# We and the lane numbers read from PSUM instead of SBUF in a graph layer's edge stage

### What does this kernel compute?

```python
def _gine_layer(x, src, dst, edge_attr, eps, We, be, W1, b1, gamma, beta, W2, b2):
    e = edge_attr @ We + be                   # edge_attr (20000, 1), We (1, 512)
    m = relu(x[src] + e)
    agg = segment_sum(m, dst, num_segments=x.shape[0])
    h = ((1.0 + eps) * x + agg) @ W1 + b1
    mu = mean(h, axis=0)
    var = mean(square(h - mu), axis=0)
    h = (h - mu) * rsqrt(var + BN_EPS) * gamma + beta
    return relu(relu(h) @ W2 + b2)
...
for l in range(4):
    x = _gine_layer(x, src, dst, edge_attr, ...)   # dst is sorted
```

### What was edited?

The row of We is copied by ScalarE once a layer into PSUM bank 7, and the lane numbers once by VectorE into bank 6; the sum and the comparison of every edge tile read them there. Edge sums have three banks instead of four, and so have the turned blocks and the dense products, whose bank now goes round over the layers. The sum on VectorE waits for ScalarE's copy and no longer for the load itself. The branch for unsorted edges, which these inputs do not take, is changed in the same manner.

```diff
-ACC = 4
+ACC = 3
 MISC = ACC
+NM = 3
+
+LANES, EDGE = 6, 7
...
+            def edge_row(l):
+                act.wait_ge(s_lwe, (l + 1) * 16)
+                nc.scalar.copy(ps[:, EDGE, :], web[:, :]).then_inc(s_row, 1)
             act.wait_ge(s_vec, 1)
+            edge_row(0)
             for l in range(L):
...
-                            turned_in(b, MISC + fill_of(b) % ACC).then_inc(s_ra, 1)
+                            turned_in(b, MISC + (l * FILLS + fill_of(b)) % NM).then_inc(s_ra, 1)
...
                 if l < L - 1:
+                    edge_row(l + 1)
                     for t in range(NT):
                         act.wait_ge(s_sg, HB + l * NT + t + 1)
...
+            chain(V.tensor_copy(ps[:, LANES, 0:P], lane[:, :]))
             for l in range(L):
-                dve.wait_ge(s_lwe, (l + 1) * 16)
+                dve.wait_ge(s_row, l + 1)
...
-                    V.tensor_scalar(oneh[:, g % RING, 0:n], lane[:, 0:n], dloc[:, SEQ[q]:SEQ[q] + 1], None,
+                    V.tensor_scalar(oneh[:, g % RING, 0:n], ps[:, LANES, 0:n], dloc[:, SEQ[q]:SEQ[q] + 1], None,
                                     ALU.is_equal).then_inc(s_y, 1)
...
-                    V.scalar_tensor_tensor(ring[:, k, :], web[:, :], wT[:, SEQ[q]:SEQ[q] + 1], ring[:, k, :],
+                    V.scalar_tensor_tensor(ring[:, k, :], ps[:, EDGE, :], wT[:, SEQ[q]:SEQ[q] + 1], ring[:, k, :],
                                            ALU.mult, ALU.add).then_inc(s_y, 1)
...
-                    if u < ACC:
-                        at_least(pe, s_rd, (l - 1) * NT + NT - ACC + u + 1)
+                    if u < NM:
+                        at_least(pe, s_rd, (l - 1) * NT + NT - NM + u + 1)
```

More of the change, by code:

```diff
@@ L294, in build @@
         s_g = [sem(f"gathered{k}") for k in range(RING)]
+        s_row = sem("We_in_psum")
         s_y = sem("messages_summed")
@@ L632, in _ @@
                                 act.wait_ge(s_tr, l * FILLS + fill_of(2 * g, c) + 1)
-                                biased(g, c, MISC + fill_of(2 * g, c) % ACC).then_inc(s_ra, 1)
+                                biased(g, c, MISC + (l * FILLS + fill_of(2 * g, c)) % NM).then_inc(s_ra, 1)
                 if l == 0:
@@ L644, in _ @@
                         act.wait_ge(s_ot[l], b + 1)
-                        turned_in(b, MISC + b % ACC).then_inc(s_or[l], 1)
+                        turned_in(b, MISC + b % NM).then_inc(s_or[l], 1)
                     for g in range(NG):
@@ L649, in _ @@
                             act.wait_ge(s_ot[l], u + 1)
-                            biased(g, c, MISC + u % ACC).then_inc(s_or[l], 1)
+                            biased(g, c, MISC + u % NM).then_inc(s_or[l], 1)
                 act.wait_ge(s_var, l + 1)
@@ L856, in _ @@
                                             ALU.add, ALU.is_equal).then_inc(s_oy[l], 1)
-                            V.scalar_tensor_tensor(ring[:, 0, :], web[:, :], wT[:, bass.ds(o, 1)], ring[:, 0, :],
+                            V.scalar_tensor_tensor(ring[:, 0, :], ps[:, EDGE, :], wT[:, bass.ds(o, 1)], ring[:, 0, :],
                                                    ALU.mult, ALU.add).then_inc(s_oy[l], 1)
@@ L890, in _ @@
                     dve.wait_ge(s_tr, l * FILLS + u + 1)
-                    V.tensor_tensor(xs[:, t, :], ps[:, MISC + u % ACC, :], b2b[:, :], ALU.add).then_inc(s_rd, 1)
+                    V.tensor_tensor(xs[:, t, :], ps[:, MISC + (l * FILLS + u) % NM, :], b2b[:, :], ALU.add).then_inc(s_rd, 1)
                     dve.wait_ge(s_rd, l * NT + t + 1)
@@ L1118, in freed @@
                 def freed(u):
-                    if u < ACC:
-                        at_least(pe, s_rd, (l - 1) * NT + NT - ACC + u + 1)
-                    elif u - ACC < FILL_ACT:
-                        pe.wait_ge(s_ra, l * FILL_ACT + u - ACC + 1)
+                    if u < NM:
+                        at_least(pe, s_rd, (l - 1) * NT + NT - NM + u + 1)
+                    elif u - NM < FILL_ACT:
+                        pe.wait_ge(s_ra, l * FILL_ACT + u - NM + 1)
                     else:
-                        pe.wait_ge(s_rd, l * NT + u - ACC - FILL_ACT + 1)
+                        pe.wait_ge(s_rd, l * NT + u - NM - FILL_ACT + 1)
                 for q in range(ET + TAIL):
@@ L1133, in _ @@
                             freed(fill_of(b))
-                            turn_in(b, MISC + fill_of(b) % ACC).then_inc(s_tr, 1)
+                            turn_in(b, MISC + (l * FILLS + fill_of(b)) % NM).then_inc(s_tr, 1)
                     for g in range(NG):
@@ L1141, in _ @@
                                 freed(fill_of(2 * g, c))
-                                product(g, c, MISC + fill_of(2 * g, c) % ACC).then_inc(s_tr, 1)
+                                product(g, c, MISC + (l * FILLS + fill_of(2 * g, c)) % NM).then_inc(s_tr, 1)
                 if l == 0:
@@ L1157, in _ @@
                     for b in range(NT):
-                        at_least(pe, s_or[l], b - ACC + 1)
-                        turn_in(b, MISC + b % ACC).then_inc(s_ot[l], 1)
+                        at_least(pe, s_or[l], b - NM + 1)
+                        turn_in(b, MISC + b % NM).then_inc(s_ot[l], 1)
                     pe.wait_ge(s_or[l], NT)
@@ L1163, in _ @@
                             u = NT + g * KC + c
-                            pe.wait_ge(s_or[l], u - ACC + 1)
-                            product(g, c, MISC + u % ACC).then_inc(s_ot[l], 1)
+                            pe.wait_ge(s_or[l], u - NM + 1)
+                            product(g, c, MISC + u % NM).then_inc(s_ot[l], 1)
                 warm()
@@ L1174, in _ @@
                     for k in range(KC):
-                        last = T.matmul(ps[:, MISC + u % ACC, :], h1T[:, k, t * P:(t + 1) * P], w2s[:, k, :],
+                        last = T.matmul(ps[:, MISC + (l * FILLS + u) % NM, :], h1T[:, k, t * P:(t + 1) * P], w2s[:, k, :],
                                          start=k == 0, stop=k == KC - 1)
```

### What did one profiled run look like?

The page is one execution under the profiler, slowest core; times in us unless marked ns, Lnnn a source line. Parts: engine busy times, 40 slices in busy tenths (PEclk is TensorE's granted clock), DMA queues, the critical chain, the costliest instruction groups (busy, mean ns, idle before and its releaser), DMA issues.

```text
span 1659.0 us, 15781 instructions
## 1 busy us (share of the span) xinstructions
PE 1442.0 (87%) x4757; PEld 617.9 (37%) x4757; DVE 876.3 (53%) x1943; ACT 620.8 (37%) x1080; POOL 813.0 (49%) x819
## 2 busy tenths in 40 slices
PE   1788889678888968888978888899999999999995
PEld 0133324212333512223431332246764555555542
DVE  5677773467776356777537777755722222222224
ACT  2455544244554334445424554441002222222220
POOL 4777770477776067777317777710141111111205
PEclk9999999899999989999999999999999999999998
DMA  7666662566665266666436666625617999999986
GB/s 257 185 188 189 187 188 72 171 186 188 185 185 157 83 198 188 187 185 188 132 117 189 185 188 186 190 99 190 223 33 249 354 357 359 364 359 353 358 289 198
DMA packets 166154, 345.85 MB, mean 208 GB/s; under 512 B 18154, under 2 KB 89070, under 8 KB 165316
## 3 DMA queue, kind: packets, MB, share of 16 engines
q0 software_dynamic: 57600, 186.58, 39.4%
q1 hardware_dynamic: 107188, 155.83, 26.7%
q10 hardware_dynamic: 1296, 2.56, 0.5%
HBM read 307.43 MB, written 37.48 MB: 208 GB/s over the span
## 4 chain that ended last, share of the span: by engine, by line
PE 56%; POOL 21%; DMA 10%; issue 7%; DVE 3%; ACT 1%; SPq 0%; DVEq 0%; POOLq 0%; ACTq 0%
POOL flight L519 21%; PE ps L1233 13%; PE ps L1114 11%; PE ps L1175 8%; DMA flight<-x_rows,idxT 8%; PE ps L1099 7%; PE ps L1245 7%; PE ps L1202 4%; PE ps L1227 2%; DVE flight L814 2%; PE ps L1087 1%; ACT flight L611 1%; DMA flight<-expert_rows,slotx 1%; PE ps L1239 1%; PE ps L1221 1%
## 5 line engine op out<-in xcount | busy, mean ns | idle before, releaser
L519 POOL DMA_INDIRECT flight<-x_rows,idxT x628 | 688.8, 1097 | 373.5 <-DMA x_rows<-hin 182.9
L1114 PE MATMUL ps<-flight,mixed 128*64 128x512 f32 x1864 | 609.5, 626 | 161.2 <-ACT flight L611 158.5
L814 DVE SCALAR_TENSOR_TENSOR flight<-rows,wT,flight 128x512 f32<-128x512 f32 x628 | 471.6, 751 | 276.6 <-DMA flight<-x_rows,idxT 274.0
L611 ACT ACTIVATE flight<-flight 128x512 f32<-128x512 f32 x628 | 392.7, 629 | 409.3 <-DVE flight L814 407.9
L1114 PEld LDWEIGHTS ps<-flight,mixed 128*64 128x64 f32 x1864 | 130.9, 138 | 576.0 <-ACT flight L611 473.4
L1233 PE MATMUL ps<-w,turned 128*128 128x512 f32 x512 | 230.5, 593 | 0.0
L806 DVE TENSOR_SCALAR mixed<-lane,dloc 128x64 f32<-128x64 f32 (+1 forms) x628 | 166.8, 266 | 0.0
L1099 PE MATMUL ps<-turned,w1s 128*128 128x256 f32 (+1 forms) x640 | 154.7, 388 | 2.9 <-issue 2.9
L1099 PEld LDWEIGHTS ps<-turned,w1s 128*128 128x128 f32 x640 | 117.3, 192 | 66.2 <-issue 55.8
L1175 PE MATMUL ps<-w2s,hidden_ 128*128 128x512 f32 x320 | 138.3, 593 | 0.6 <-issue 0.5
L1007 DVE TENSOR_TENSOR turned<-turned,ps 128x256 f32<-128x256 f32 x64 | 27.0, 421 | 208.4 <-ACT turned L687 208.4
(11 more groups left out here) (172 smaller groups left out, 879.6 us busy)
## 6 DMA issues: line engine op xcount, KB each, us to landing
w<-in_L_ffn_w SPq DMA_DIRECT2D x128, 512.0 KB, 6.8
w2e<-in_L_ffn_w SPq DMA_DIRECT2D x64, 512.0 KB, 8.7
expert_rows<-turned SPq DMA_DIRECT2D x64, 256.0 KB, 8.7
x_rows<-hin SPq DMA_DIRECT2D x40, 256.0 KB, 2.0
flight<-x_rows,idxT POOLq DMA_INDIRECT x628, 3.7
expert_rows<-zeros_h SPq DMA_DIRECT2D x1, 4864.0 KB, 21.0
w1s<-in_L_gnn_W SPq DMA_DIRECT2D x4, 1024.0 KB, 6.7
w2s<-in_L_gnn_W SPq DMA_DIRECT2D x4, 1024.0 KB, 5.7
```

What stands on the lines that cost most here:

```text
L519: pool.indirect_dma_start(ring[:, k, :], None, xb_dram, bass.IndirectOffsetOnAxis(ap=idxT[:, SEQ[q]:SEQ[q] + 1], axis=0)).then_inc(s_g[k], 16)
L611: nc.scalar.activation(ring[:, k, :], ring[:, k, :], ACT.Relu).then_inc(s_m, 1)
L814: V.scalar_tensor_tensor(ring[:, k, :], web[:, :], wT[:, SEQ[q]:SEQ[q] + 1], ring[:, k, :], ALU.mult, ALU.add).then_inc(s_y, 1)
L1114: last = T.matmul(ps[a:a + H, w // 2 % ACC, :], oneh[:, k, at:at + H], ring[:, k, :], start=q == FIRST_OF[w], stop=q == LAST_OF[w], skip_g ...
```

### How long did it take before?

| | before |
|---|---|
| time, median of 3 runs | 1660.01 us (1659.78 to 1660.87) |
| profiled execution: time, span | 1660.91 us, 1659.0 us |
| busy share of the span: PE, DVE, ACT, POOL | 87%, 53%, 37%, 49% |
| gathers of the edge stage (L519), 628 | 688.8 us busy |
| sums on VectorE (L814), 628 | 471.6 us busy |
| relus on ScalarE (L611), 628 | 392.7 us busy |
| one-hot comparisons on VectorE (L806), 628 | 166.8 us busy |

### What did the forecast say?

GpSimd's 628 gathers of 1097 ns were taken to pace the edge stage. Of 94 us less GpSimd time, 45 to 60 us would reach the span: 1606 us, 8 times in 10 between 1582 and 1630.

### Faster or slower?

Change in run time: -5.0%.

| | before | after |
|---|---|---|
| time, median | 1660.44 us (1659.78 to 1661.84, 4 runs) | 1577.48 us (1576.56 to 1578.74, 4 runs) |
| ratio, 95% interval | | 0.950 (0.9483 to 0.9516) |
| span of the profiled execution | 1659.0 us | 1574.7 us |

The change takes 83 us, 5.0%.

The account below looks back on a forecast made before the run.

Parts of the forecast that it names:

- That the sum holds the gather, and that PSUM sets it free: Edge stage: gathers starting during VectorE's sum last longer by about what is left; the change gives 0.95 us each, 94 us.
- That only a part of these 94 us ends up in the span: Edge stage: only some 300 gathers on the chain pay, at 0.15 to 0.2 us each: 45 to 60 us.
- That the costs are small: ScalarE's four copies lie off the path, a PSUM comparison takes some tens of ns longer, three banks suffice.
- That the comparison doesn't hold a gather: Edge stage: a gather that meets a whole one-hot comparison on VectorE takes 0.94 us, so the comparison does not hold it.
- The way to slower: Edge stage: sums reading PSUM stretch VectorE's turn past 1.40 us, say 1.5: 63 us more, 1723 us; chance of slower 0.03.

### Why was the prediction wrong in its size?

The main cause is this. VectorE's sum for an edge tile read two tensors from SBUF, and a gather that GpSimd started during the sum waited until the sum was over. With the row of We in PSUM the sum has one SBUF input, nothing holds the gather, and its mean falls from 1097 to 946 ns. GpSimd's queue of gathers is what the edge stage takes its length from: the 628 gathers lost 95.0 us, 8.8 us came back as longer gaps (GpSimd's idle time) between them, and the four edge stages lost the difference, 86.2 us, of a span that lost 84.3. With We alone in PSUM the kernel took 1578.9 us, as with the whole change (1577.5); with the lane numbers alone there it took 1658.2, the time before.

- **That the sum holds the gather, and that PSUM sets it free: right.** 0.95 us a gather and 94 us of GpSimd time were forecast; 946 ns and 95.0 us were measured.
- **That only a part of these 94 us ends up in the span: wrong, and this is the step that failed.** The prediction took from the chain of work that ended last that the gathers on it, 21% of the span and some 300 of 628, could pay, and that in the stretches where TensorE is behind a faster GpSimd only waits for ring slots: 45 to 60 us. With We in PSUM for the 208 tiles of those stretches alone, the kernel lost 30.7 us, 0.148 us a tile; for the 420 others alone, 63.4 us, 0.151 us a tile. There is no difference. The chain ran through TensorE there, but GpSimd did not wait: before the change its gaps between gathers were 190.7 us in all for 624 gaps, and 0.30 us each make 187. Of the 22 places where the chain came from TensorE to a gather, 21 had the ordinary gap. So the ring of eight slots took up what TensorE was late, and TensorE caught up before the slots ran out. The right sum was GpSimd's own: 95.0 us of shorter gathers less what comes back as gaps, 8.8 us.
- **That the costs are small: right.** The sum stays at 749 ns; the comparison is 61 and 25 ns longer and off the path; three banks each for edge sums and dense products cost nothing that shows (ratio to the kernel before 0.9993, interval 0.998 to 1.0006, with them and the lane numbers alone in PSUM).
- **That the comparison doesn't hold a gather: wrong, though without effect on the time.** It was read from one gather that took 0.94 us, but there the comparison began 0.03 us after the gather, so that the row was no test of one under way. Ten gathers of the kernel before that started 0.08 to 0.14 us into a comparison took 0.96 to 0.99 us. That is rare: with the comparison reading SBUF and the sum PSUM the gathers take 948 ns on average. So two SBUF inputs are only half of the condition (see the last section).
- **The way to slower**, VectorE's work for a tile growing beyond the 1.40 us from one gather to the next, did not come near: VectorE is busy 630.5 us in stretches of 793.3 us, 1.00 us a tile.

The Trainium skill, "SBUF — State Buffer", section "Who interferes with whom", says that VectorE and GpSimd share a second pair of SBUF ports, and "A DVE instruction with two SBUF inputs contends with a GpSimd instruction that reads SBUF". The gather reads its row numbers (idxT) from SBUF, and the trace agrees: 1097 ns with two SBUF inputs in the sum, 946 with one. The same section infers that a plain sum of two tensors leaves descriptor generation alone; here such a sum, with both tensors in SBUF, kept the indirect gathers at 1085 ns. Whether the reading of the row numbers or the making of the descriptors waited, no run shows.

### What carries over to other kernels?

When GpSimd issues indirect DMAs in a loop, compare the duration of one that starts alone with the mean: a surplus that follows what VectorE has left to run is a wait, and one operand of VectorE moved to PSUM took it away here at no cost to the sum (749 against 751 ns). To size such a gain take the queue that paces the stage, its busy time plus gaps beyond the usual one, and not its share of the chain of work that ended last: with a ring between the engines the chain may run through a late consumer while the producer never stops. After this change the chain puts 3% on the gathers where it put 21%, and still the gaps beyond 0.30 us are only some 12 of the 793 us.

### What did the runs show of the hardware that was not expected?

- A one-input instruction of VectorE holds a gather too, where it reads SBUF at double rate: with the sum replaced by an addition of the edge weight alone, one number per row, 490 ns for 512 columns, the gathers took 1019 ns. Batch-norm statistics, with one input at 0.99 ns a column, were under way at the start of six gathers of the changed kernel and held none. The Trainium skill, "SBUF — State Buffer", section "Who interferes with whom", names the fast two-port forms of `tensor_scalar` beside the two-input ones; this run agrees, though no run changes the rate alone.
- A gather is held by a sum that is under way when it starts and still runs about 0.12 us later, and then until that ends: 1.08 us with 0.2 to 0.3 us left at the start, 1.17 us with 0.3 to 0.4 us. Before the change 138 of the 628 gathers met no sum at this point, and 17 met one that had begun 0.09 us before the gather or later; those 17 took 0.94 to 0.96 us.
- It goes the other way as well: with the comparison in SBUF and the gathers no longer held, comparisons that start 0.45 to 0.65 us into a gather take 0.40 us on average instead of 0.25 to 0.28, many ending with it, and those that start earlier, 0.2 to 0.4 us in, don't. The sum with two SBUF inputs shows nothing of this kind: before the change those that start 0.45 to 0.65 us into a gather take their 0.75 us. The lanes in PSUM spare that, to no gain in time here.
